# A wait on ScalarE's place in the order before each indirect send of GpSimd

## The chip, the cores and the metric

One Trainium2 chip, one core of it. The metric is the device time of one execution in microseconds (us); the time of a kernel is the median of its runs. Every profile shown is of one execution.

## The reference

The input x is 16 batches of 256 rows by 512 columns, ctx_2048 likewise. Four layers are added to x one after the other, each on a layer norm of x:

```python
x = x + _L0_xattn_ref(_layernorm(x), ctx_2048, ...)        # attention over 512 positions, latent 128, then norm, relu, projection
x = x + _L0_ffn_ref(_layernorm(x), W_base, b_base, ...)     # 512x512 matmul plus a rank-8 update of 2 of 8 experts
x = x + _L1_xattn_ref(_layernorm(x), ctx_2048, ctx_2048, gamma)   # 8 heads of 32 rows, 512x512 scores each
x = x + _L1_ffn_ref(_layernorm(x), router_weight, gate_proj, up_proj, down_proj)
```

The last layer is a mixture of 64 experts: for each of the 4096 rows, a softmax over 64 logits, the 8 largest, their weights normalized; each expert takes at most 256 rows (its slots, in order of row number), computes silu(x gate) * (x up), then down, and the weighted results are added to the rows.

## The kernel before

**Two phases.** The first runs through the 16 batches: the first attention and the first feed-forward layer ("prepare"), the 8-head attention ("chunks") and the routing ("dispatch"). The second runs through the 64 experts on the rows gathered for them.

**One order for five engines.** The first phase has no planner at run time. `schedule` gives every event a place on one axis, counted in slots: slot n is key chunk n of the 8-head attention. There are `BC` = 32 key chunks to a batch, 512 in all; a chunk is one head's 128 keys against 512 queries. Every engine gets its own list, sorted by place, and works through it in order. Events on different engines meet through semaphores alone, so an engine may run ahead of or behind the place on the axis.

- A **key chunk** n: TensorE multiplies `k_stack` with `q_stack` (L702), ScalarE takes the exponential into `p_t` (L968) and adds one to `free[n % 2]`, so that `free[n % 2] >= n // 2 + 1` says that ScalarE has done chunk n.
- A **score chunk** (L693) 20 slots ahead of it gives VectorE the maxima (L1222, `max_col`). When 16 of them are in, TensorE transposes `max_col` (L725) and the maxima go as extra rows into `q_stack`.
- **GpSimd's adds** (L1499): in every 16 slots, for chunks 16q+4 to 16q+7, `p_sum` is set to the sum of two `p_t`. An add waits for `free` of its chunk. ScalarE may write `p_t` four chunks later only after that add.
- **Prepare on GpSimd**: small ops between them. `lat_rstd` (L1471, L1473) is the inverse deviation of the latent norm; VectorE scales `theta` with it (L1139, L1143). `rstd`, `rstd2`, `rstd4` serve the layer norms.
- **Dispatch** of batch b: VectorE writes the normalized rows into `rows[b % 2]` (L1261) and the numbers of the slots into `slot_i[b % 2]` (L1320, semaphore `slots_ok`). Then GpSimd sends them: HALF * TOPK = 16 indirect DMAs (L1511), each of 128 rows to their slots in `slot_rows` in HBM. Before VectorE writes `rows[b % 2]` for batch b it waits until the sends of batch b-2 have landed (`sent`).

The 16 sends of batch b have the places 32(b+1) + 48 + 2 * place, so one every second slot, without a gap from batch to batch. Numbers that matter below, for batch 6: place 0 is slot 272, place 15 is slot 302; place 2 is slot 276, just before the adds of chunks 276 to 279 at slots 277 to 280; `lat_rstd` of batch 10 has slot 281. In GpSimd's list from slot 272: three sends, two adds, a send (place 3), two adds, a send (place 4), `lat_rstd`, two sends. At slot 302.25, right behind place 15, stands the small `rstd` of dispatch.

**Semaphore waits** go through the class `Waits`, which keeps the highest value that an engine has waited for on each semaphore and issues no second wait for what is already reached. A send waits for `slots_ok` and, once, for `slots_filled`:

```python
k, n = divmod(place, TOPK)
w.wait_ge(slots_ok, b + 1)
w.wait_ge(slots_filled, 16 * (NEXP + 1 + N_ZERO))
e.indirect_dma_start(
```

Of the kernel before, what the change touches and what calls it, by code (L numbers as in the profile page):

```python
# [66 lines left out]
              "top1": 43.75, "top2": 43.75, "place0": 44.5, "place1": 44.5, "place2": 46.5}  # L67
GPSIMD_OUT = {"rstd": 14.25, "send": 48}
SEND_STEP = 2
SYNC_OUT = {"out": 10}  # L70

TENSOR_TAIL = {"sums0": -4, "sums2": -3.5, "sums1": 0.25}
# [15 lines left out]
def schedule(dims, prepare, tail, maxima, dispatch, core):  # L88

    B, HALF, NHEAD, C = dims["B"], dims["HALF"], dims["NHEAD"], dims["T"] // P
    H4 = NHEAD // HALF
    QUAD, SLOTS = C * H4, NHEAD * C
    AHEAD = LEAD * H4
    out = []
    if "fill" in core:
        late = dims["NEXP"] - FIRST_FILLS
        out += [(prepare["k0"] - PREPARE, 0, ("fill", n)) for n in range(FIRST_FILLS)]
        out += [(FILL_FROM + n * FILL_SLOTS / late - PREPARE, 0, ("fill", FIRST_FILLS + n)) for n in range(late)]  # L100
    for n in range(B * SLOTS):
        if "key" in core:
            out.append((n, 0, ("key", n)))
        if "score" in core:
            out.append((n - AHEAD, 1, ("score", n)))
        if "add" in core and n // H4 % C == 1:
            out.append((n + 1, 2, ("add", n)))
        if "weighted" in core and n % H4 == 0:
            out.append((n + WEIGHTED, 2, ("pv", n // H4)))
    for quad in range(B * HALF):  # L110
        out += [(QUAD * (quad + 1) - AHEAD - 1 + o, 3, ("tail", quad, what)) for what, o in maxima.items()]
        out += [(QUAD * (quad + 1) + o, 3, ("tail", quad, what)) for what, o in tail.items()]
    for b in range(B):
        out += [(SLOTS * b - PREPARE + o, 4, ("prep", b, what)) for what, o in prepare.items()]
        for what, o in dispatch.items():
            for n in range(HALF * dims["TOPK"] if what == "send" else 1):
                out.append((SLOTS * (b + 1) + o + n * SEND_STEP, 5, ("disp", b, what, n)))
    return [(at, ev) for at, _, ev in sorted(out, key=lambda x: x[:2])]
# [22 lines left out]
def build(nc, a, out, out_odd, slots_dram, dims):  # L141
    B, HALF, T, L, NHEAD, DQ, NE, NEXP, CAP, TOPK, NRANK = (
        dims[k] for k in ("B", "HALF", "T", "L", "NHEAD", "DQ", "NE", "NEXP", "CAP", "TOPK", "NRANK"))
# [20 lines left out]
    BC = NHEAD * C  # L164
# [4 lines left out]
    gpsimd_order = schedule(dims, GPSIMD, {}, {}, GPSIMD_OUT, ("add",))  # L169
    sync_order = schedule(dims, SYNC, {}, SYNC_MAX, SYNC_OUT, ("fill",))  # L170

# [16 lines left out]
    with stack:  # L188
        def sem(name):
            return stack.enter_context(nc.semaphore(name))  # L190
# [8 lines left out]
        free = [sem(f"bank_free{i}") for i in range(8)]  # L199
# [1224 lines left out]
        def _(e):  # L1424
            w = Waits(e)

            def norm_rstd(m, r, done, off=None):
                e.tensor_scalar(r[:, :], m[:, :, 1], EPS, None, ALU.add).then_inc(pool_step, 1)
                w.wait_ge(pool_step, step.up())
                o = e.tensor_tensor(r[:, :], r[:, :], neg_half[:, :], ALU.pow)  # L1430
                if off is not None:
                    o.then_inc(pool_step, 1)
                    w.wait_ge(pool_step, step.up())
                    e.tensor_tensor(off[:, :], m[:, :, 0], r[:, :], ALU.mult).then_inc(pool_step, 1)
                    w.wait_ge(pool_step, step.up())
                    o = e.tensor_scalar(off[:, :], off[:, :], -1.0, None, ALU.mult)
                o.then_inc(done, 1)
# [64 lines left out]
            def dispatch(b, what, place=0):  # L1502
                if what == "rstd":
                    w.wait_ge(out_moments, 2 * b + 2)
                    w.wait_ge(rows_ok, 2 * b)
                    norm_rstd(row_mv4, row_rstd4, out_rstd_ok)
                elif what == "send":
                    k, n = divmod(place, TOPK)
                    w.wait_ge(slots_ok, b + 1)
                    w.wait_ge(slots_filled, 16 * (NEXP + 1 + N_ZERO))  # L1510
                    e.indirect_dma_start(  # L1511
                        out=slots_dram, in_=rows[b % 2][:, k, :], in_offset=None,
                        out_offset=bass.IndirectOffsetOnAxis(ap=slot_i[b % 2][:, k, n:n + 1].bitcast(U32), axis=0),
                        bounds_check=NSLOT - 1, oob_is_err=False).then_inc(sent[b % 2], 16)
# [22 lines left out]
            for _, ev in gpsimd_order:  # L1537
                if ev[0] == "prep":
                    prepare(ev[1], ev[2])
                elif ev[0] == "add":  # L1540
                    add_weights(ev[1])
                elif ev[0] == "disp":
                    dispatch(*ev[1:])
# [75 lines left out]
```

## Time and profile before

| | us |
|---|---|
| median of 3 runs | 1693.87 |
| lowest, highest | 1692.98, 1694.51 |
| the profiled execution, its own time | 1695.57 |
| its span in the profile | 1693.8 |

| engine | busy us | share of the span |
|---|---|---|
| TensorE (PE) | 1508.3 | 89% |
| VectorE (DVE) | 1279.5 | 76% |
| ScalarE (ACT) | 990.8 | 58% |
| GpSimd (POOL) | 803.4 | 47% |

The span holds two things that the time of a run has too, and the run's own time is 1.8 us longer. A share is a mean over stages: in the long middle of the first phase TensorE has little idle time, at the change from the first phase to the second it has much. PE, DVE, ACT and POOL are the engines' names in the rows; SP is SyncE, which issues the plain DMAs. L1511 is line 1511 of the kernel. "idle before <-releaser" in a row is the time that the engine stood idle before that instruction, and what ended it.

### The profile page before, as it was taken

To read this page: it belongs to the slowest core of one execution; us is meant where nothing else is said; L and a number is where in the kernel's file an instruction comes from. 1 tells how busy PE (TensorE), PEld (TensorE's weight loads), DVE (VectorE), ACT (ScalarE), POOL (GpSimd) and SP (SyncE) were. 2 spreads that over 40 slices of the span, in tenths; PEclk is the share of its full clock that TensorE was granted. 3 is DMA by queue.
4 is the path that set the end of the run, shared out by engine and by line. 5 is a ranking of instruction groups with operands and counts; after the bars stand their busy time and mean duration, and the time that the engine had idled before them with its cause. 6 is when DMAs were issued, how large, how long until landed. Compare 5 with 4: busy or idle time off the path is not lost. (4 is left out here: it accounts for less than half of the span.)

```text
span 1693.8 us, 25739 instructions
## 1 busy us (share of the span) xinstructions
PE 1508.3 (89%) x8528; PEld 977.2 (58%) x8528; DVE 1279.5 (76%) x2866; ACT 990.8 (58%) x1874; POOL 803.4 (47%) x893
## 2 busy tenths in 40 slices
PE   4689999999999999999999998816999999999970
PEld 2444444544544544544544543316999999999960
DVE  3376678778778788787787787436999999999950
ACT  3336656656656656656656654504767767767740
POOL 5122234555555555555556556772444444444440
PEclk9789999999999999999999998957999999999985
DMA  9968784645644534533433422126999999999969
GB/s 312 311 206 281 245 278 125 187 131 158 183 132 158 164 122 145 148 98 120 137 84 94 115 61 60 35 88 234 299 311 314 302 308 318 299 310 314 302 93 195
DMA packets 156099, 329.25 MB, mean 194 GB/s; under 512 B 28010, under 2 KB 38122, under 8 KB 154944
## 3 DMA queue, kind: packets, MB, share of 16 engines
q1 hardware_dynamic: 115968, 247.80, 44.5%
q0 software_dynamic: 40000, 79.82, 21.7%
q8 instruction: 68, 1.11, 0.3%
q14 instruction: 63, 0.52, 0.1%
HBM read 149.64 MB, written 173.21 MB: 191 GB/s over the span
## 5 line engine op out<-in xcount | busy, mean ns | idle before, releaser
L1222 DVE TENSOR_REDUCE max_col<-bank 128x1 f32<-128x512 f32 x512 | 340.5, 682 | 154.9 <-PE bank L693 154.6
L968 ACT ACTIVATE p_t<-bank 128x512 f32<-128x512 f32 x512 | 294.4, 597 | 218.8 <-PE bank L702 215.0
L1511 POOL DMA_INDIRECT slot_rows<-row,slot_i x256 | 267.2, 1044 | 103.9 <-issue 68.9
L702 PE MATMUL bank<-q_stack,k_stack 98*128 98x512 f32 x512 | 275.6, 540 | 9.9 <-ACT p_t L968 5.1
L1499 POOL TENSOR_TENSOR p_sum<-p_t 128x512 f32<-128x512 f32 x128 | 169.0, 1329 | 132.7 <-ACT p_t L968 131.2
L811 PE MATMUL bank<-x_slots_t_hi,gate_up_hi 128*128 128x256 f32 x768 | 228.3, 297 | 1.5 <-DVE x_slots_t_lo L1353 1.4
L813 PE MATMUL bank<-x_slots_t_lo,gate_up_hi 128*128 128x256 f32 x768 | 218.0, 284 | 0.0
L812 PE MATMUL bank<-x_slots_t_hi,gate_up_lo 128*128 128x256 f32 x768 | 217.7, 283 | 0.0
L693 PE MATMUL bank<-k_stack,q_stack 96*128 96x512 f32 x512 | 212.5, 416 | 5.4 <-DVE max_col L1222 5.0
L702 PEld LDWEIGHTS bank<-q_stack,k_stack 98*128 98x128 f32 x512 | 97.0, 190 | 195.6 <-issue 167.0
L1553 POOL DMA_INDIRECT out_rows<-y_slots,row_ids x64 | 102.1, 1595 | 155.9 <-ACT y_slots L1050 142.3
L1553 POOL DMA_INDIRECT out_rows_odd<-y_slots,row_ids x64 | 100.8, 1575 | 128.5 <-ACT y_slots L1050 119.1
L811 PEld LDWEIGHTS bank<-x_slots_t_hi,gate_up_hi 128*128 128x128 f32 x768 | 147.4, 192 | 4.6 <-DVE x_slots_t_lo L1353 1.8
L812 PEld LDWEIGHTS bank<-x_slots_t_hi,gate_up_lo 128*128 128x128 f32 x768 | 147.5, 192 | 2.3
L813 PEld LDWEIGHTS bank<-x_slots_t_lo,gate_up_hi 128*128 128x128 f32 x768 | 147.1, 192 | 0.0
L714 PE MATMUL bank<-p_t,v_t 128*32 128x512 f32 x1024 | 137.3, 608 | 0.2 <-DVE head_sb L1238 0.2
L1378 DVE TENSOR_TENSOR gate_up_lo<-gate_up,gate_up_hi 128x768 fp32r<-128x768 f32 x128 | 124.8, 976 | 12.7 <-ACT gate_up_hi L1059 11.3
L693 PEld LDWEIGHTS bank<-k_stack,q_stack 96*128 96x128 f32 x512 | 98.8, 193 | 54.4 <-issue 29.3
L671 PE MATMUL bank<-base_w,x_t 128*128 128x512 f32 x256 | 124.7, 599 | 0.0
L1050 ACT ACTIVATE y_slots<-bank,x_slots 128x512 f32<-128x512 f32 x128 | 88.0, 687 | 51.5 <-PE bank L832 51.5
L797 PE MATMUL bank<-ident,x_slots 128*128 128x128 f32 x512 | 77.9, 275 | 38.8 <-DMA x_slots<-slot_rows 38.8
L1059 ACT CAST gate_up_hi<-gate_up 128x768 fp32r<-128x768 f32 x128 | 106.1, 831 | 9.5 <-DMA gate_up<-in_gate_up 9.4
(187 smaller groups left out, 3072.7 us busy)
## 6 DMA issues: line engine op xcount, KB each, us to landing
gate_up<-in_gate_up SPq DMA_DIRECT2D x64, 768.0 KB, 8.0
slot_rows<-row SPq DMA_DIRECT2D x64, 577.0 KB, 9.0
x_slots<-slot_rows SPq DMA_DIRECT2D x64, 577.0 KB, 6.2
k_stack<-prob SPq DMA_DIRECT2D x192, 128.0 KB, 4.2
down<-in_down SPq DMA_DIRECT2D x64, 384.0 KB, 8.7
q_stack<-x_t SPq DMA_DIRECT2D x128, 128.0 KB, 2.7
out_rows_odd<-row SPq DMA_DIRECT2D x17, 512.0 KB, 6.0
x<-in_x SPq DMA_DIRECT2D x16, 512.0 KB, 4.0
```

The source lines that it names most:

```text
L693: e.matmul(psum[2 + n % 2][:, :], q_st[b % 2][0:SK, head, c * P:(c + 1) * P], k_st[b % 2][0:SK, head, :], start=True, stop=True).then_inc( ...
L702: e.matmul(psum[n % 2][:, :], k_st[b % 2][0:SKM, head, j * P:(j + 1) * P], q_st[b % 2][0:SKM, head, :], start=True, stop=True).then_inc(fu ...
L714: m = e.matmul(psum[4][h * DQ:(h + 1) * DQ, :], v_t[b % 2][:, j, head + h, :], p_t[step % 2][:, h, :], start=j == 0, stop=j == C - 1)
L811: e.matmul(dst, gu_hi[nw][:, c, cols], xt_hi[e_ % 2][:, c, :], start=c == 0, stop=False)
L812: e.matmul(dst, gu_lo[nw][:, c, cols], xt_hi[e_ % 2][:, c, :], start=False, stop=False)
L813: m = e.matmul(dst, gu_hi[nw][:, c, cols], xt_lo[e_ % 2][:, c, :], start=False, stop=c == C - 1)
L968: e.activation(p_t[step % 2][:, h, :], psum[n % 2][:, :], ACT.Exp, scale=SCALE).then_inc(free[n % 2], 1)
L1222: e.tensor_reduce(max_col[quad % 2][:, h, c:c + 1], psum[2 + n % 2][:, :], X, ALU.max, negate=True).then_inc(free[2 + n % 2], 1)
L1378: e.tensor_tensor(gu_lo[nw][:, cs, :], gu[i][:, cs, :], gu_hi[nw][:, cs, :].bitcast(F32), ALU.subtract).then_inc(gu_lo_ok, 1)
L1499: e.tensor_tensor(p_sum[:, h, :], p_t[(step - 1) % 2][:, h, :], p_t[step % 2][:, h, :], ALU.add).then_inc(p_sum_ok, 1)
L1511: e.indirect_dma_start(out=slots_dram, in_=rows[b % 2][:, k, :], in_offset=None, out_offset=bass.IndirectOffsetOnAxis(ap=slot_i[b % 2][:, ...
L1553: e.indirect_dma_start(out=out_odd if e_ % 2 else out, out_offset=bass.IndirectOffsetOnAxis(ap=row_ids[e_ % NI][:, q, :].bitcast(U32), axi ...
```

## The change

Each send gets one more wait: for ScalarE's key chunk one slot in front of the send's own place. Place p of batch b stands at slot 32(b+1) + 48 + 2p and waits for chunk 32(b+1) + 47 + 2p; where that is 512 or more there is no wait. In batch 6, places 0 to 15 wait for chunks 271, 273, ... 301. Order, data and every other wait stay.

```diff
 GPSIMD_OUT = {"rstd": 14.25, "send": 48}
 SEND_STEP = 2
+SEND_LAG = 1
 SYNC_OUT = {"out": 10}
...
                     k, n = divmod(place, TOPK)
                     w.wait_ge(slots_ok, b + 1)
                     w.wait_ge(slots_filled, 16 * (NEXP + 1 + N_ZERO))
+                    chunk = BC * (b + 1) + GPSIMD_OUT["send"] + SEND_STEP * place - SEND_LAG
+                    if chunk < B * BC:
+                        w.wait_ge(free[chunk % 2], chunk // 2 + 1)
                     e.indirect_dma_start(
                         out=slots_dram, in_=rows[b % 2][:, k, :], in_offset=None,
```

## Rows read from the trace of the kernel before

**Rows 1.** Window of one batch: busy us of PE, PEld, DVE, ACT, POOL; PEclk, DMA.

```profile
654.00:718.00 64.00, 62.13 (x318) 31.80 (x318) 51.08 (x128) 40.65 (x81) 36.11 (x42) 1.00 0.45 131
```

**Rows 2.** Waits from 100 to 1100 us: in total, times, longest.

```profile
PE bank L725 <- DVE max_col L1222: 18.6, 12, 1.6
...
DVE theta L1139 <- POOL lat_all L1473: 10.7, 12, 0.9
```

**Rows 3.** Timeline, one cycle from 645 to 674 us: start, duration, engine, line.

```profile
650.78 0.60 ACT L968 ACTIVATE p_t<-bank 128x512 f32<-128x512 f32 x1
...
651.83 0.72 POOL L1430 TENSOR_TENSOR row_rstd<-row_rstd,neg_half 128x2 f32<-128x2 f32 x1
...
654.03 0.17 DVE L1320 TENSOR_SCALAR slot_i<-slot 128x16 int32<-128x16 f32 x1
654.99 1.07 POOL L1511 DMA_INDIRECT slot_rows<-row,slot_i  x1 [2.44 <-DVE slot_i L1320]
...
656.87 0.72 DVE L1261 TENSOR_SCALAR row<-x,row_mv,row_rstd 128x512 f32<-128x512 f32 x1
...
657.65 0.98 POOL L1511 DMA_INDIRECT slot_rows<-row,slot_i  x1 [0.30 <-issue]
...
659.83 0.60 ACT L968 ACTIVATE p_t<-bank 128x512 f32<-128x512 f32 x1 [0.41 <-PE bank L702]
...
661.16 0.60 ACT L968 ACTIVATE p_t<-bank 128x512 f32<-128x512 f32 x1 [0.23 <-PE bank L702]
...
661.90 2.62 POOL L1499 TENSOR_TENSOR p_sum<-p_t 128x512 f32<-128x512 f32 x2 [3.27 <-ACT p_t L968]
...
663.33 1.74 DVE L1244 TENSOR_TENSOR x<-x,head_sb 128x512 f32<-128x512 f32 x1
...
664.66 1.27 POOL L1511 DMA_INDIRECT slot_rows<-row,slot_i  x1
...
665.95 2.52 POOL L1499 TENSOR_TENSOR p_sum<-p_t 128x512 f32<-128x512 f32 x2
...
668.64 1.00 POOL L1511 DMA_INDIRECT slot_rows<-row,slot_i  x1 [0.17 <-issue]
...
669.98 0.58 POOL L1473 TENSOR_TENSOR lat_all<-lat_all,neg_half 128x1 f32<-128x1 f32 x1
670.60 0.75 DVE L1139 SCALAR_TENSOR_TENSOR theta<-theta,lat_all,ln_gamma 128x512 f32<-128x512 f32 x1 [0.90 <-POOL lat_all L1473]
...
672.88 0.27 PE L725 MATMUL bank<-ident,max_col 128*16 128x128 f32 x1 [1.55 <-DVE max_col L1222]
```

**Rows 4.** Timeline, the same place in a batch before the first send.

```profile
222.12 0.19 POOL L1471 TENSOR_SCALAR lat_all<-lat_all 128x1 f32<-128x1 f32 x1 [0.63 <-DVE lat_all L1134]
...
225.42 0.27 PE L725 MATMUL bank<-ident,max_col 128*16 128x128 f32 x1
```

**Rows 5.** Timeline, the last two batches with chunks left, 1041 to 1088 us.

```profile
1042.63 2.36 ACT L968 ACTIVATE p_t<-bank 128x512 f32<-128x512 f32 x4 [0.57 <-PE bank L702]
...
1043.85 2.54 POOL L1499 TENSOR_TENSOR p_sum<-p_t 128x512 f32<-128x512 f32 x2
...
1049.23 0.60 ACT L968 ACTIVATE p_t<-bank 128x512 f32<-128x512 f32 x1 [0.26 <-POOL p_sum L1499]
...
1080.74 2.27 ACT L968 ACTIVATE p_t<-bank 128x512 f32<-128x512 f32 x4
...
1081.97 2.77 POOL L1499 TENSOR_TENSOR p_sum<-p_t 128x512 f32<-128x512 f32 x2 [0.52 <-ACT p_t L968]
...
1087.29 0.60 ACT L968 ACTIVATE p_t<-bank 128x512 f32<-128x512 f32 x1 [1.67 <-POOL p_sum L1499]
```

**Rows 6.** The chain that ended last, at the last send: start, length, what.

```profile
1149.19 2.27 DMA slot_rows<-row,slot_i
```

**Rows 7.** Timeline of TensorE around a fall of its clock.

```profile
208.07 0.47 PE L702 MATMUL bank<-q_stack,k_stack 98*128 98x512 f32 x1 [2.56 <-DMA q_stack<-max_lo]
```

**Rows 8.** Windows as in rows 1, just behind it.

```profile
210.00:212.00 2.00, 2.00 (x8) 1.16 (x4) 0.50 (x2) 1.25 (x3) 0.00 (x0) 0.50 1.03 383
```

## The prediction

> **What bounds the kernel now.** I read the windows first, then TensorE's waits, then the timeline of one batch on all engines, then the chain that ended last. The window of one batch [rows 1] shows TensorE busy 62.13 of 64.00 us at the full granted clock, 1.00: the first phase is bound by TensorE, and what it can lose or win lies in 1.87 us of idle time. The waits [rows 2] say where most of that is: L725, 1.55 us in each of 12 batches, behind VectorE; and VectorE's L1139 waited 12 times, 0.9 us each, for GpSimd's `lat_rstd`. The timeline [rows 3] joins the two. From 661.90 us on GpSimd runs without a gap of note: two adds, a send, two adds, a send, `lat_rstd`, done at 670.56. Only then do L1139 and its successor run on VectorE, then the last two `max_col`, and TensorE, which has been standing for 1.55 us, starts L725 at 672.88. A batch before the first send tests that [rows 4]: there `lat_rstd` is the one that waits (0.63 us for VectorE), and L725 starts with no idle time before it. So in the 12 batches the end of GpSimd's run sets TensorE's start, microsecond for microsecond, and the two sends inside the run are what TensorE pays for.
>
> The last part, chunks without prepare, has a second such place: ScalarE's exponential waits for an add, 1.67 us at 1087.29 [rows 5]. The end of the phase is a row of sends whose last landed 2.27 us after its start [rows 6]; their chunks would be 512 and more, so they get no wait.
>
> **The change, part by part.** Nothing is removed or moved in the order; waits are added. Of 256 sends, 217 have a chunk below 512. For 54 of them nothing is issued, since the add in front has waited for the same chunk (places 3, 4, 11 and 12); 163 waits remain. To see which of these bind I set each send's start in the trace against the end of the exponential it will wait for. Place 2 of batch 6 starts at 657.65, but its chunk, 275, ends at 659.83 + 0.60 = 660.43; the chunk of place 15 of batch 5, 269, ends at 651.38, when the ops behind that send already run [rows 3]. Too early for their chunk in this way are places 0, 1, 2, 10, 14 and 15, and place 9 by its wake-up alone; places 5 to 8 and 13 start 1.5 us or more after it. Batches 0 to 11 repeat this; 12 and 13 come by themselves below.
>
> What a late wait costs: a send that found GpSimd idle started 654.99 - 654.20 = 0.79 us after its releaser `slot_i` was done, and took 1.07 us [rows 3]. I take both for the new wait: from the chunk's end to the send's end 1.86 us, to the next instruction 1.88 us (an add follows a send after 0.02: 664.66 + 1.27 = 665.93, then 665.95).
>
> *Place 2, on the path.* New end: 660.43 + 1.88 = 662.31 us. The add behind it started at 661.90. Queued behind that add are the other adds, places 3 and 4 and `lat_rstd`, and VectorE, ScalarE (`theta` again) and TensorE wait for the last. So the whole run begins 0.41 us later. No gap inside the run can absorb it, and TensorE has no later idle time in the batch to give back.
>
> The run's length can change too, since one VectorE instruction runs against it. L1244 started at 663.33, just behind the second add, and took 1.74 us: it ended 0.55 us after that add's end (661.90 + 2.62 = 664.52, 665.07) [rows 3], and the send at 664.66 took 1.27 us where others take 1.00. With the run 0.41 us later, L1244 comes while the first add runs (662.31 to 663.6) and can go between the two. Then the send loses its extra 0.27 us, and the second add may be held by up to L1244's 0.55 us. Bounds for a cycle: 0.41 - 0.27 = 0.14 us where it does not hold the add, 0.41 - 0.27 + 0.55 = 0.69 us where it holds it fully. I take 0.5: the row where L1244 had to wait for an add's whole rest is nearer to the upper end.
>
> The Trainium skill ("SBUF — State Buffer", section "SBUF: two separate sides") says of this pair that a VectorE instruction with two SBUF inputs and a GpSimd instruction that reads SBUF exclude each other, the one that starts first keeping the port to its end. Row 663.33 agrees, L1244 ending only after the add. By that rule the second add would be held fully, the upper bound of the paragraph above.
>
> *Places 0, 1, 9, 10, 14.* Behind each stands only the next send, which waits longer, but for place 10. That one delays an add by under 1 us; ScalarE needs this add four chunks later, and the prepare op behind it waits for VectorE anyway. Cost 0; with that cover gone, under 1 us a cycle.
>
> *Place 15.* It now starts at 651.38 + 0.79 = 652.17 and ends at 653.24. Behind it stands dispatch's `rstd`, whose second op ended at 652.55 and will end near 654.3; VectorE wants it for L1261 at 656.87 [rows 3]. Covered by more than 2 us. L1261 also overwrites the rows that this send reads, so the send must have landed. From its start that leaves 4.7 us; the last send of all took 2.27 [rows 6]. I take 0; the bound is in the rivals.
>
> *The sums.* Places 2 of batches 0 to 11 lie before the 12 waits of L725: 12 x 0.5 = 6.0 us (1.7 to 8.3).
>
> The two batches behind them have no `lat_rstd`, but adds that ScalarE waits for [rows 5]. Batch 13: chunk 499 is the first of four at 1080.74, ends 1081.31, and the add that started at 1081.97 would start at 1081.31 + 1.88 = 1083.19, 1.2 later; the pair took 2.77 us there against 2.52 [rows 3], which I take to be VectorE's L1244 in its way, and gets 0.25 back. That add is in front of the 1.67 us wait: 1.0 us. Batch 12: chunk 467 ends 1043.22, the add goes from 1043.85 to 1045.10, 1.25 later; the exponential at 1049.23 waited 0.26 for such an add already, but no row says that TensorE wants its result at once. Between 0 and 1.25 I take 0.6. Together 1.6 us.
>
> The wait instructions themselves stand on a GpSimd that idles 28 of 64 us [rows 1]: 0. DMA: the same bytes, spread more evenly; SP's queue is untouched, and no row of the middle shows TensorE waiting for a transfer, so no gain.
>
> Sum 6.0 + 1.0 + 0.6 = 7.6 us on the profiled execution, 1695.57 (span 1693.8), 1703.2. That run stands 1.7 us above the median; on the median, 1693.87 + 7.6 = **1701.5 us**.
>
> **Rivals.**
>
> *L1244 holds the second add fully: slower still.* The cycle then costs 0.69 us, the sum is 8.3 + 1.6 = 9.9 us, 1703.8. It decides if the add behind L1244 ends 0.5 us later than two adds need; the rows show the reverse case alone, L1244 behind an add. The rule of the Trainium skill named above would make it so.
>
> *The wake-up is hidden: no change.* An add that waited for chunk 276 started 0.14 us after it (661.16 + 0.60, 661.90). If the send woke so fast, it would start at 660.57, end by 661.6 and be in time for 661.90; the sum is 0 in the cycles and the run stays at 1693.9 to 1695. The price decides from 0.40 us of wake-up on (661.90 - 660.43 - 1.07); the send at 654.99 needed 0.79, in all such cycles. Against it. Near it lies the forecast's own lower end: 0.14 us a cycle and 0 to 1.6 behind, 1695.6 to 1697.2.
>
> *Place 15 lands too late.* VectorE would wait at L1261 with `max_col` behind it. From 4.7 us from start to landing on it decides; sends in a crowd may need more than 2.27 us. At 7 us it costs VectorE 2.3 us, of which TensorE might see 1.5: with twelve, 18 us more, 1719. For it speaks that the send now falls among other transfers; against it that it is alone on its queue.
>
> *The longer idle time lowers TensorE's clock.* After 2.56 us of idle time at 205.5 to 208.07 the granted clock fell to 0.50 [rows 7, 8]. With 1.55 us at L725 it stayed at 1.00 [rows 1]; now that becomes about 2.1. If the clock fell for 3 us at each L725, each would cost 1.5 us more: 1701.5 + 18 = 1719.
>
> *A gain.* The bursts gone, L1244 and the end of its wait come 0.9 us earlier; TensorE waits nowhere for it as long as `lat_rstd` is later. I find no place for more than the 0.3 us of idle time left in a batch, 12 x 0.3: 1690.
>
> **How the numbers follow.** What a measurement of this kernel can tell from no change is about 0.2%, 3.4 us. Chances: the forecast's mechanism 0.70 (in it 0.2 for L1244 holding the add fully, and 0.06 below +3.4 us), hidden wake-up 0.13, place 15 late 0.07, the clock 0.05, a gain 0.05. Faster 0.05, same 0.13 + 0.06, rounded to 0.20, slower 0.75. The mechanism alone spans 1.7 to 8.3 plus 0 to 2.5 us: 1695.6 to 1704.7. The range for 8 in 10 reaches down to the hidden wake-up and a little above the upper end: 1694.0 to 1707.5.
>
> **What would show it.** Right: in the profile after, the send before the first add of each cycle starts 0.8 us after ScalarE's chunk, that add about 0.4 us later against it; L1139's wait grows from 0.90 to near 1.4, L725's from 1.55 to near 2.0 us, twelve times; L1261 waits for nothing; the place of the second phase and its length stay. Wrong: L725's wait as before (hidden wake-up), a wait of VectorE at L1261 for `slot_rows`, a granted clock below 1.00 in the middle, or a send that now takes longer in another place.

## The result, and the profile after

| | before | after |
|---|---|---|
| median, us | 1693.09 (8 runs) | 1705.86 (8 runs) |
| lowest, highest | 1691.97, 1695.14 | 1703.58, 1709.61 |
| profiled execution, own time and span | 1695.57, 1693.8 | 1708.07, 1706.3 |

The ratio is 1.0075 with a 95% interval of 1.0065 to 1.0086: 12.8 us slower. The forecast was 7.6 us slower. Lines above 70 stand one higher after the change: L726 is the L725 of before, L1140 is L1139, L1245 is L1244, L1500 the adds; the send is L1515.

The waits after (100 to 1100 us; total, times, longest), to set against [rows 2]:

```profile
POOL slot_rows L1515 <- ACT p_t L969: 177.4, 101, 6.6
...
PE bank L726 <- DVE max_col L1223: 20.1, 12, 3.1
...
DVE theta L1140 <- POOL lat_all L1474: 13.9, 12, 4.0
```

GpSimd now waits 101 times for ScalarE. The other two rows are a surprise: one of the 12 waits became 3.1 and 4.0 us, and the other eleven have kept their length, (20.1 - 3.1) / 11 = 1.55 us and (13.9 - 4.0) / 11 = 0.90 us. The window of batch 6 looks like [rows 1] too:

```profile
654.00:718.00 64.00, 62.12 (x318) 31.68 (x317) 51.00 (x127) 40.63 (x81) 36.10 (x43) 1.00 0.44 128
```

So the loss must be read otherwise: event by event. The start of L726 in one trace less the start of L725 in the other gives a difference that should be flat. It rises by 0.33 us in each cycle with sends, 0.19 in the first (the two events in front of batch 6's cycle stand at 608.94 and 648.89 us before, 608.65 and 648.60 after, both -0.29; the one behind it at 672.88 and 672.91, +0.03). In batch 7 it rises by 2.06 us (736.83, 738.92) and in the next 40 us by 1.64 (776.74, 780.47). From 992.51 (997.59 after) to the key chunk of 1087.94 us (1100.14 after) it goes from 5.08 to 12.20, and the last send starts 13.5 later (1149.19 in [rows 6], 1162.67). The sum is some 12 x 0.33 + (2.06 + 1.64 - 0.33) + 7.1 = 14.4 us, and 1.3 more in the last sends; the run was some 2 us ahead before the first send, and the second phase gets 1.0 back.

**A cycle.** The timeline of after, the place of [rows 3]:

```profile
659.66 0.60 ACT L969 ACTIVATE p_t<-bank 128x512 f32<-128x512 f32 x1 [0.41 <-PE bank L703]
...
661.03 0.97 POOL L1515 DMA_INDIRECT slot_rows<-row,slot_i  x1 [1.03 <-ACT p_t L969]
...
662.02 2.53 POOL L1500 TENSOR_TENSOR p_sum<-p_t 128x512 f32<-128x512 f32 x2
...
663.15 1.95 DVE L1245 TENSOR_TENSOR x<-x,head_sb 128x512 f32<-128x512 f32 x1
...
664.71 1.26 POOL L1515 DMA_INDIRECT slot_rows<-row,slot_i  x1 [0.17 <-issue]
...
665.76 0.19 PEld L694 LDWEIGHTS bank<-k_stack,q_stack 96*128 96x128 f32 x1 [0.45 <-DVE max_col L1223]
...
670.02 0.58 POOL L1474 TENSOR_TENSOR lat_all<-lat_all,neg_half 128x1 f32<-128x1 f32 x1
670.63 0.75 DVE L1140 SCALAR_TENSOR_TENSOR theta<-theta,lat_all,ln_gamma 128x512 f32<-128x512 f32 x1 [0.89 <-POOL lat_all L1474]
...
672.91 0.27 PE L726 MATMUL bank<-ident,max_col 128*16 128x128 f32 x1 [1.55 <-DVE max_col L1223]
```

Place 2 starts 661.03 - (659.66 + 0.60) = 0.77 us after its chunk and the add follows it at once. Relative to the chunk of this run the add starts 0.29 us later than before (662.02 - 659.66 = 2.36, before 661.90 - 659.83 = 2.07). L1245 comes at 663.15, while the first add runs, and ends at 665.10, 0.55 us behind the pair's end (664.55). Before, it came in the second add and also ended 0.55 us behind the pair. It did not get in between the adds, and it held up neither. The pair itself takes 2.53 us instead of 2.62, so that its end is 0.20 us later. VectorE is late by as much, its maxima too, and TensorE pays 0.21 us at L694 (a wait of 0.45 us, 0.24 in the kernel before).

The other 0.12 us of the cycle's 0.33 were lost before place 2, at place 14 of batch 5. Its send, late by its wait, now runs beside VectorE's L1277 (the L1276 of before):

```profile
645.70 0.99 POOL L1515 DMA_INDIRECT slot_rows<-row,slot_i  x1 [1.07 <-ACT p_t L969]
...
646.22 0.53 DVE L1277 TENSOR_SCALAR r_exp<-r_exp,r_inv 128x64 f32<-128x64 f32 x2
```

And before, where that send started at 645.09:

```profile
646.51 0.42 DVE L1276 TENSOR_SCALAR r_exp<-r_exp,r_inv 128x64 f32<-128x64 f32 x2
```

L1277 takes 0.11 us longer, and what follows on VectorE, ScalarE and TensorE (L623) is 0.12 us later. So it is in 11 of the 12 cycles; no place 14 stands in front of the first, and that one rises by 0.19 us alone. At the end GpSimd, VectorE and TensorE have all moved by the same amount, and that is why L1140 and L726 still wait 0.89 and 1.55 us.

**Batch 7.** After, from place 0 on:

```profile
720.64 1.08 POOL L1515 DMA_INDIRECT slot_rows<-row,slot_i  x1 [2.38 <-ACT p_t L969]
726.01 0.99 POOL L1515 DMA_INDIRECT slot_rows<-row,slot_i  x1 [4.29 <-issue]
727.30 0.98 POOL L1515 DMA_INDIRECT slot_rows<-row,slot_i  x1 [0.30 <-issue]
728.29 2.53 POOL L1500 TENSOR_TENSOR p_sum<-p_t 128x512 f32<-128x512 f32 x2
...
736.63 0.75 DVE L1140 SCALAR_TENSOR_TENSOR theta<-theta,lat_all,ln_gamma 128x512 f32<-128x512 f32 x1 [4.05 <-POOL lat_all L1474]
...
738.92 0.27 PE L726 MATMUL bank<-ident,max_col 128*16 128x128 f32 x1 [3.14 <-DVE max_col L1223]
```

And before:

```profile
722.19 0.98 POOL L1511 DMA_INDIRECT slot_rows<-row,slot_i  x1 [2.17 <-issue]
723.47 0.97 POOL L1511 DMA_INDIRECT slot_rows<-row,slot_i  x1 [0.30 <-issue]
725.85 2.62 POOL L1499 TENSOR_TENSOR p_sum<-p_t 128x512 f32<-128x512 f32 x2 [1.40 <-ACT p_t L968]
```

GpSimd's sequencer (the part that issues its instructions) stands 3.25 us inside the sending of place 1 in both traces: between two register instructions, 718.72 to 721.97 us before and 722.53 to 725.80 after. Before, GpSimd was ahead of its work, and the add still waited 1.40 us for its chunk. Now the stretch begins only when the wait for the chunk is over; the add comes 2.44 us later, and L726 waits 3.14 us. Behind that, TensorE's clock falls to its lower level (0.50, 1.2 GHz) for 3.4 us, which is the step of 1.64 us in the next 40 us:

```profile
736.00:740.00 4.00, 1.08 (x3) 0.48 (x4) 2.98 (x5) 0.88 (x2) 3.07 (x3) 0.92 0.35 133
740.00:744.00 4.00, 4.00 (x13) 1.12 (x13) 3.04 (x5) 0.00 (x0) 0.00 (x0) 0.66 0.21 77
```

**The last batches.** The chain of work that ended last (start, length, what), after:

```profile
1050.69 2.66 DVE x L1245
...
1069.83 2.67 DVE x L1245
...
1075.92 3.31 PE bank L756 x16
```

And before:

```profile
1045.41 1.53 DVE x L1244
...
1063.43 1.52 DVE x L1244
...
1067.46 1.77 PE bank L755 x16
```

In both, L1244 (L1245) lies on the chain: here VectorE, not TensorE, is short of time. It takes 1.13 and 1.15 us longer. The timeline says why:

```profile
1050.28 2.52 POOL L1500 TENSOR_TENSOR p_sum<-p_t 128x512 f32<-128x512 f32 x2
1050.61 2.74 DVE L1245 TENSOR_TENSOR x<-x,head_sb 128x512 f32<-128x512 f32 x1
...
1054.02 0.50 PE L694 MATMUL bank<-k_stack,q_stack 96*128 96x512 f32 x1 [1.89 <-DVE max_col L1223]
```

The pair started late, L1245 came 0.33 us into its first add, and waited through both. Before, it came in the second add ([rows 5] has the pair at 1043.85; L1244 started 1.48 us after it):

```profile
1045.33 1.62 DVE L1244 TENSOR_TENSOR x<-x,head_sb 128x512 f32<-128x512 f32 x1
```

TensorE then stands for 1.89 us, before for 0.76. After the second such place its clock falls for 10 us, where it was 1.00 before:

```profile
1072.00:1076.00 4.00, 2.84 (x11) 2.39 (x12) 3.12 (x6) 1.68 (x4) 3.78 (x3) 0.73 0.37 131
1076.00:1080.00 4.00, 4.00 (x20) 3.24 (x23) 1.35 (x4) 0.28 (x2) 1.97 (x2) 0.50 0.02 2
1080.00:1084.00 4.00, 4.00 (x19) 1.04 (x11) 2.15 (x10) 1.74 (x6) 0.47 (x1) 0.50 0.01 4
```

L756 on the chain then takes 3.31 us instead of 1.77. Of the 7.1 us, 2.3 are TensorE's longer waits at L694 in the two places and 3.8 the lower clock behind them; 0.9 come at the last key chunks, where ScalarE waits for GpSimd's adds.

### The profile page after: what moved, and what is told of

It is laid out like the page before. It is cut to its first block and busy times, and to the rows that moved or that the text cites. A ratio compares the mean times of both kernels' runs of the same rounds, so it can differ in the third digit from the quotient of the medians.

```text
span 1706.3 us, 25725 instructions
## 1 busy us (share of the span) xinstructions
PE 1518.3 (89%) x8528; PEld 978.6 (57%) x8528; DVE 1282.8 (75%) x2866; ACT 991.0 (58%) x1874; POOL 806.1 (47%) x893
## 5 line engine op out<-in xcount | busy, mean ns | idle before, releaser
L1515 POOL DMA_INDIRECT slot_rows<-row,slot_i x256 | 268.6, 1049 | 235.5 <-ACT p_t L969 179.3
L694 PE MATMUL bank<-k_stack,q_stack 96*128 96x512 f32 x512 | 212.9, 417 | 7.9 <-DVE max_col L1223 7.5
L1500 POOL TENSOR_TENSOR p_sum<-p_t 128x512 f32<-128x512 f32 x128 | 168.6, 1333 | 75.8 <-ACT p_t L969 74.8
L694 PEld LDWEIGHTS bank<-k_stack,q_stack 96*128 96x128 f32 x512 | 99.2, 194 | 58.0 <-issue 29.3
```

The costliest lines, as they stand in the source:

```text
L694: e.matmul(psum[2 + n % 2][:, :], q_st[b % 2][0:SK, head, c * P:(c + 1) * P], k_st[b % 2][0:SK, head, :], start=True, stop=True).then_inc( ...
L1500: e.tensor_tensor(p_sum[:, h, :], p_t[(step - 1) % 2][:, h, :], p_t[step % 2][:, h, :], ALU.add).then_inc(p_sum_ok, 1)
L1515: e.indirect_dma_start(out=slots_dram, in_=rows[b % 2][:, k, :], in_offset=None, out_offset=bass.IndirectOffsetOnAxis(ap=slot_i[b % 2][:, ...
```

## The experiments

The theory from these traces: three separate losses, (a) a late place 2 in each cycle, (b) the 3.25 us stretch of batch 7, (c) late adds in the last batches that make L1245 wait through two of them, with the clock behind (b) and (c). All experiments ran on other chips, where the kernel before takes 1688.3 to 1688.9 us, so ratios and steps are compared, not times. "Cycle" is the step of L726 per cycle, "batch 7" the two steps there, "last batches" the growth from the L726 that stood at 992.51 us in the kernel before to its key chunk of 1087.94 us. All are differences to the first trace of before, worked out from starts.

| kernel | us over before | ratio (95%) | cycle | batch 7 | last batches |
|---|---|---|---|---|---|
| the change, first trace | +12.8 | 1.0075 (1.0065 to 1.0086) | 0.33 | 2.06 + 1.64 | 7.1 |
| the change again | +14.1 | 1.0090 (1.0075 to 1.0105) | 0.32 | 2.06 + 1.62 | 6.2 |
| no wait at place 2 | +12.1 | 1.0068 (1.0053 to 1.0082) | 0.02 | 2.06 + 1.62 | 6.9 |
| wait at place 2 only | +7.0 | 1.0048 (1.0035 to 1.0061) | 0.21 | 0.20 + 0.03 | 3.5 |
| batches 0 to 11 only | +8.5 | 1.0050 (1.0037 to 1.0063) | 0.32 | 2.06 + 1.64 | 0.0 |
| batches 12 and 13 only | +6.3 | 1.0043 (1.0027 to 1.0058) | 0.00 | 0.0 | 6.7 |
| no wait at batch 7, place 1 | +8.8 | 1.0052 (1.0039 to 1.0065) | 0.32 | 0.31 + 0.03 | 6.1 |
| lag 3 | -0.5 | 0.9996 (0.9987 to 1.0005) | -0.06 | -0.10 + 0.03 | 0.0 |
| lag -1 | +121.9 | 1.0713 (1.0698 to 1.0728) | 5.4 + 4 | 5.5 + 3.5 | 11.1 |
| send between the adds, last batches | +9.0 | 1.0055 (1.0042 to 1.0068) | 0.34 | 2.07 + 1.54 | 1.8 |
| place 4 behind lat_rstd, no waits | -11.5 | 0.9933 (0.9919 to 0.9946) | -0.98 | -1.00 + 0.02 | 0.0 |
| places 3 and 4 behind, no waits | -19.1 | 0.9889 (0.9874 to 0.9904) | -1.51 | -1.53 + 0.04 | -1.2 |
| the same, with the waits | -4.1 | 0.9975 (0.9966 to 0.9984) | -1.18 | -0.15 + 0.04 | 10.1 |

**The change again**, unaltered, as the measure for the rest.

> The change itself once more, on the chip of the other runs, as their measure: 12 to 13 us over the kernel before, steps of 0.33 us a cycle, 2 us at batch 7. Whether the clock falls after its waits may differ from the first profile, and with it where up to four times 1.6 us appear.

14.1 us, with the same steps. The sum of the three, 12 x 0.32 + (2.06 + 1.62 - 0.33) + 6.2 = 13.4 us, accounts for it.

**No wait at place 2.**

```diff
-                    if chunk < B * BC:
+                    if chunk < B * BC and place != 2:
```

> The change, but place 2 of every batch, the send in front of the adds, keeps no wait of its own; the other 15 places keep theirs. Theory: the loss of 12.8 us has three parts: place 2 makes the adds late in 12 cycles (0.33 us each, about 4 us), it makes the adds of batches 12 and 13 late, with the fall of TensorE's clock behind them (about 6 to 7 us), and a 3.25 us stretch inside the send at place 1 of batch 7 now stands behind that send's wait (about 3.5 us). Only the third is left here: 1696.7 us (1694.5 to 1699). In the trace the adds at 661.9 start as in the kernel before. Rival one, every wait costs something on its own (overhead or transfers spread in time): 15 of 16 of the loss are left, 1705. Rival two, place 15 is what costs: nothing changes, 1705.9.

(a) is confirmed: 0.02 us a cycle. Place 14's 0.12 us is still in it, and the rest of the cycle gives 0.10 back, 0.07 of it because the pair takes 2.55 us instead of 2.62. But the time fell far less than expected, for two reasons. The last batches still lose 6.9 us: place 1 of batch 12 waits too. It starts at 1043.62 us, 0.78 us after its own chunk's end (1042.84), takes 1.18 us, and the adds come 0.5 us late without place 2 waiting for anything (L1245 takes 2.07 us); 18 us on, place 10 does the same (its add 1.15 us later than before against this run's chunks, L1245 2.76 us long). I had given places 1 and 10 a cost of 0. The second reason is in this trace alone: at batch 6, after the same 1.55 us of idle time as always, the granted clock fell.

```profile
669.05 0.27 PE L726 MATMUL bank<-ident,max_col 128*16 128x128 f32 x1 [1.55 <-DVE max_col L1223]
```

```profile
669.00:673.00 4.00, 3.94 (x9) 1.29 (x13) 2.36 (x5) 0.26 (x1) 0.72 (x1) 0.57 0.43 156
```

That cost 1.82 us (710.82 against 712.84, after 669.05 against 672.88). In no other trace did the clock fall there, with a wait of the same length: a fall after a wait of this size is possible, not certain. It may be part of why runs with the waits scatter more (1703.6 to 1709.6) than runs without (1692.0 to 1695.1); that is not shown.

**Wait at place 2 only.**

```diff
-                    if chunk < B * BC:
+                    if chunk < B * BC and place == 2:
```

> The mirror: only place 2 waits, the other 15 places run as in the kernel before. Theory: the 12 cycles (about 4 us) and the last two batches (6 to 7 us) stay, the stretch at place 1 of batch 7 is hidden again: 1703 us (1699 to 1705). Rival one, a cost of every wait: 1694. Rival two, place 15: 1693.1, as before.

The middle as expected in kind: (b) is gone, 0.21 us a cycle instead of 0.33. 7.0 us, in the lower part of what was expected: the last batches lose 3.5, not 6 to 7, since place 10 does its part there. The missing 0.12 us of a cycle is place 14's, which does not wait here: L1277 takes 0.42 us again in every cycle.

**Batches 0 to 11, and 12 and 13.** The condition `b < 12`, and `b >= 12`.

> The waits for the sends of batches 0 to 11 alone; batches 12 and 13 send as before. Theory: 12 times 0.33 us and batch 7's 3.5 us are left, the last two batches' 6 to 7 us are gone: 1700.5 us (1698.5 to 1702.5). Rival, the clock and the crowd at the end make it whatever the middle does (the middle alone costs nothing): 1693 to 1695. If the forecast of 6.0 us for the 12 cycles was right as it stood and batch 7 adds nothing: 1699.1, so that only the trace (the steps of L726, cycle by cycle) tells these two apart.

> The complement of the run with batches 0 to 11: only the sends of batches 12 and 13 wait (25 waits at most). Theory: the middle is as in the kernel before, step by step; in the last batches the adds start 0.5 to 1.3 us later, VectorE's L1245 then comes during the first of two adds and is held through both, TensorE waits for its maxima and loses clock behind that. 4 to 8 us over the kernel before, 2 to 3 of them at the adds of chunk 468. If the parts add up, this run's loss and the 8.5 us of the first twelve batches give some 13 us. Rival, the losses overlap or the end of the phase absorbs them: under 2 us.

The losses are separate and add up: 8.5 + 6.3 = 14.8 us against the change's 14.1, and each half's steps are those of the change in its own part and flat in the other. The 8.5 are above the middle of what was expected; the steps give 12 x 0.32 + 3.4 = 7.2, inside the interval (6.2 to 10.6).

**No wait at place 1 of batch 7**, one wait less of 163.

```diff
-                    if chunk < B * BC:
+                    if chunk < B * BC and (b, place) != (7, 1):
```

> The change without the wait of one single send, place 1 of batch 7 (the send inside which GpSimd stood 3.25 us, in the kernel before too, but there ahead of time). Theory: the stretch lies again in time in which GpSimd has nothing to do, place 2 and the adds of that batch start as in the other batches, and 3.4 us come back: 1702.4 us (1701 to 1704). In the trace L726 of that cycle steps by 0.33 us, not 2.06, and TensorE's clock stays at 1.00 behind it. Rival, the long stretch is itself a result of the waits or moves to another send: as the change, 1705.9.

```profile
719.78 0.98 POOL L1515 DMA_INDIRECT slot_rows<-row,slot_i  x1 [2.16 <-issue]
721.17 0.97 POOL L1515 DMA_INDIRECT slot_rows<-row,slot_i  x1 [0.42 <-issue]
722.16 2.52 POOL L1500 TENSOR_TENSOR p_sum<-p_t 128x512 f32<-128x512 f32 x2
```

The stretch is ahead of the chunk again ("2.16 <-issue", as before the change), and L726's steps there are 0.31 and 0.03. (b) is shown: 14.1 - 8.8 = 5.3 us between the medians, against 3.35 by the steps; the two were timed on different chips.

**Lag 3.**

```diff
-SEND_LAG = 1
+SEND_LAG = 3
```

> The change with SEND_LAG = 3: each send waits for the chunk three slots in front of its place. Theory: the loss comes from sends that end after the time at which the next add could start, not from having waits. Place 2 is then released before chunk 274's end plus 0.8 us, over 1 us ahead of the add, place 1 of batch 7 gets its 3.25 us stretch done in time, and in the last batches the adds start as before. About the time before: 0 to 2 us over it (ratio 1.000 to 1.001). Rival, waits cost as such, or TensorE's clock falls because sends are spread: +8 to +13 us as with the change.

No difference, and the steps are flat from the first send to the last batches. The waits as such, the spread of the sends and their number cost nothing that these runs can tell (-2.2 to +0.8 us).

**Lag -1.**

```diff
-SEND_LAG = 1
+SEND_LAG = -1
```

> The dose turned up: SEND_LAG = -1, each send waits for the chunk one slot behind its own place. Theory: place 2 is woken two chunks (2.6 us) later than in the change, the adds start some 3 us later than in the kernel before, and each of the 12 cycles costs about 2.9 us instead of 0.33; TensorE's idle time at L726 is then over 4 us, and the granted clock falls behind it in most cycles (1.6 us each). 12 x 2.9 = 35, up to 12 x 1.6 = 19 of clock, and 10 to 20 in the last batches: 45 to 75 us over the kernel before. Rival, the loss is in the last batches and the clock alone, and the cycles cost little: under 25 us.

121.9 us, twice what was expected. The waits of this trace (100 to 1180 us):

```profile
DVE theta L1140 <- POOL lat_all L1474: 54.9, 12, 4.6
...
PE bank L726 <- DVE max_col L1223: 36.0, 12, 3.2
...
DVE row L1262 <- DMA slot_rows<-row,slot_i: 32.1, 12, 4.5
```

The steps are 5.4 and 3.5 to 4.6 us in turn (once 9.1). Of the second, TensorE's idle time is only 1.0 us more than before; most of the rest is the clock, which falls at every wait of L726 of about 3.1 us, for 3.4 or 6.8 us. From 270 to 1000 us it stands at its lower level for about 60 us, which at half speed is some 30 us of the loss (an estimate); 19 at most were expected. Left out of the estimate was that L1262 now waits 12 times for place 15 of two batches earlier to land, 2.7 us each. That is the prediction's rival "place 15 lands too late"; at the change's dose it occurs once, near the end (3.5 us). The experiment shows that lateness is what costs, not how much of it each mechanism takes.

**A send between the adds in the last batches**, on top of the change.

```diff
+                late = -0.5 if what == "send" and b >= 12 and n in (3, 11) else 0
-                out.append((SLOTS * (b + 1) + o + n * SEND_STEP, 5, ("disp", b, what, n)))
+                out.append((SLOTS * (b + 1) + o + n * SEND_STEP + late, 5, ("disp", b, what, n)))
```

> The change, with places 3 and 11 of batches 12 and 13 moved between the first two adds of their group (half a slot earlier), so that no two adds stand back to back where L1245 comes. Theory: L1245 was held through two adds because nothing stood between them; now it gets its turn while the send runs, takes under 2 us instead of 2.7, TensorE's L694 waits about 1 us less there, and without that idle time the clock stays up more often: 2 to 6 us less than the change. Rival, L1245's length doesn't matter for the end, the later adds do: no gain, or a loss of about 1 us since the second add now comes a send later.

```profile
1047.85 1.30 POOL L1501 TENSOR_TENSOR p_sum<-p_t 128x512 f32<-128x512 f32 x1
1048.18 1.52 DVE L1246 TENSOR_TENSOR x<-x,head_sb 128x512 f32<-128x512 f32 x1
1049.31 1.26 POOL L1516 DMA_INDIRECT slot_rows<-row,slot_i  x1 [0.17 <-issue]
...
1050.36 0.50 PE L695 MATMUL bank<-k_stack,q_stack 96*128 96x512 f32 x1 [0.68 <-DVE max_col L1224]
```

The first add is as late as before (1.2 us), L1246 (the L1245 of the change) comes 0.33 us into it as before, and takes 1.52 us instead of 2.74. TensorE waits 0.68 us instead of 1.89, the clock stays at 1.00 from 1040 to 1088 us, and the last batches lose 1.8 us instead of 6.2, 1.4 of it at the last key chunks; 9.0 us over the kernel before instead of 14.1. The second add, now a send later, costs little. This settles (c): 4.4 of the 6.2 us came from L1245 waiting through two adds, and from the clock behind it. The trace alone shows less of the gain: its clock falls once more behind these batches (for 6.8 us from 1091.6), and its last send starts 7.0 us later than in the kernel before, against 8.0 in the change again. It is the slowest of the five executions; the 5.1 us rest on the medians.

**Sends behind lat_rstd**, on the kernel before, without the change's waits: place 4 alone, then places 3 and 4.

```diff
+                late = {4: 1.25}.get(n, 0) if what == "send" else 0
-                out.append((SLOTS * (b + 1) + o + n * SEND_STEP, 5, ("disp", b, what, n)))
+                out.append((SLOTS * (b + 1) + o + n * SEND_STEP + late, 5, ("disp", b, what, n)))
```

The second has `{3: 3.25, 4: 1.5}`.

> The kernel before, without the change's waits, with one send of 16 moved in GpSimd's order: place 4, which stands between the last add and lat_rstd, goes right behind lat_rstd (slot 281.25 of batch 6 instead of 280). Theory (the prediction's own: the end of GpSimd's run sets TensorE's start): lat_rstd is done 1.2 us earlier, L725's wait of 1.55 us falls to about 0.35 in 12 cycles: 14 us less than the kernel before (10 to 15; ratio 0.991 to 0.994). Rival, something else sets L725 (VectorE's own work): no change.

> As the run beside it, but place 3 too goes behind lat_rstd, so that the four adds stand back to back. If VectorE's L1244 gets in between two adds, lat_rstd is done 2.3 us earlier and the whole wait of L725 goes: 18 us less than the kernel before. Theory from the last batches of the change (there L1245 took 2.7 us, the rest of both adds): L1244 is held until the fourth add ends, 2.5 us longer than before, VectorE is late with the latent sums and the maxima, and most of the gain is lost: between 6 us less and 20 us more than the kernel before, and in the trace L1244 takes over 4 us.

Both beat both kernels: 11.5 and 19.1 us under the kernel before, the first as expected, the second as its more hopeful case. The two sends inside GpSimd's run were what TensorE paid for. My fear for the second did not come true in the cycles, and the timeline shows why:

```profile
645.55 2.62 POOL L1500 TENSOR_TENSOR p_sum<-p_t 128x512 f32<-128x512 f32 x2 [3.29 <-ACT p_t L969]
...
646.98 1.73 DVE L1245 TENSOR_TENSOR x<-x,head_sb 128x512 f32<-128x512 f32 x1
...
648.49 2.60 POOL L1500 TENSOR_TENSOR p_sum<-p_t 128x512 f32<-128x512 f32 x2 [0.32 <-ACT p_t L969]
...
651.71 0.19 POOL L1472 TENSOR_SCALAR lat_all<-lat_all 128x1 f32<-128x1 f32 x1 [0.63 <-DVE lat_all L1135]
```

The third add waits 0.32 us for its chunk, so the four do not stand back to back, and L1245 gets in. `lat_rstd` now waits for VectorE, as in [rows 4]: the wait for `max_col` at L726 (the L725 of before) is gone.

**The same with the waits.** Both edits together.

> The change on top of the order with places 3 and 4 behind lat_rstd, in which lat_rstd waits 0.63 us for VectorE. Theory: with half a microsecond of cover behind the adds, place 2's 0.3 us a cycle costs nothing any more in 12 cycles; batch 7's stretch still costs 1.5 to 3.5 us and the last batches 5 to 8, so 7 to 11 us over the run without the waits (-18.8), that is 8 to 12 us under the kernel before. Rival, the cost of a cycle is not a matter of cover: 12 to 13 us over it, 6 under the kernel before.

This expectation failed both ways: 15 us over the run without the waits, in the medians. A cycle still costs 1.51 - 1.18 = 0.33 us, cover or no cover. The cover was behind the adds, and the loss lies in front of it: 0.12 us at place 14, and 0.21 us on the path from the first pair's end through L1245 and VectorE's maxima to TensorE. Nothing covers that. And in the last batches there is now a true row of four adds:

```profile
1025.06 4.94 POOL L1501 TENSOR_TENSOR p_sum<-p_t 128x512 f32<-128x512 f32 x4
1025.40 5.16 DVE L1246 TENSOR_TENSOR x<-x,head_sb 128x512 f32<-128x512 f32 x1
...
1031.22 0.80 PE L695 MATMUL bank<-k_stack,q_stack 96*128 96x512 f32 x1 [4.30 <-DVE max_col L1224]
```

L1246 came 0.34 us into the first and waited through all four: 5.16 us, against 2.74 for two and 1.52 for one.

## Why the prediction was right in its direction, and where its sum failed

**Place 2, the terms that held.** The wake-up (0.77 to 0.79 us after the chunk), the add right behind the send, a late run of GpSimd twelve times, no cost of the wait instructions, no gain from spreading the sends: all as written, and the run without a wait at place 2 takes the cycles' loss to 0.02 us. A cycle was put at 0.5 us and costs 0.33: 12 x 0.33 = 4.0 us against 6.0, inside the bounds of 0.14 to 0.69. Only 0.21 of the 0.33 are place 2's; the 0.12 of place 14 was put at 0, since "behind each stands only the next send". Behind it stands that send alone, but beside it VectorE works.

**The step on L1244 failed in its working.** "With the run 0.41 us later, L1244 comes while the first add runs and can go between the two": it came there, and did not go between. It ended behind the pair as before. So the send kept its extra 0.27 us (1.26) and the second add was not held (the pair took 2.53): neither bound's mechanism. What was left is the later start, 0.29 us (0.41 were forecast; the send took 0.97 us, not 1.07), less the 0.09 us that the pair ran shorter. The Trainium skill ("SBUF — State Buffer", section "SBUF: two separate sides") has the instruction that starts first keep the port to its end. That a waiting VectorE instruction gets no turn between two GpSimd instructions that follow one another is what these traces add; the rival that drew on that section, L1244 holding the second add, did not occur.

**The sign to look for was wrong.** "L1139's wait grows from 0.90 to near 1.4, L725's from 1.55 to near 2.0 us": both stayed, since by then VectorE and the maxima are late by the same 0.33 us. A cycle got longer without any listed wait of GpSimd's successors getting longer.

**Place 1 of batch 7 was missed.** "Behind each stands only the next send, which waits longer" counted place 1 at a normal 1 us. The trace of before showed the send at 722.19 with 2.17 us of "issue" in front of it. Its price was nothing while GpSimd was ahead; the wait took that away: 3.4 us, of which the clock takes 1.64.

**Batches 12 and 13 were the mis-sized term.** 1.6 us were forecast, from adds that ScalarE waits for; 6 to 7 were lost. The step looked at the adds' successors alone. Their neighbour on VectorE, L1244, is on the chain in this stretch, and its length depends on which of two adds it meets. Places 1 and 10, given 0, act here too. The part that the step did see, an add in front of ScalarE's last exponentials, was about right: 1.0 us forecast for batch 13, 0.9 and 1.2 in the change's two traces. Part of the loss is the rival "longer idle time lowers TensorE's clock", which I had placed at L725 with a chance of 0.05; it came at batch 7 and in the last batches instead.

Of the rivals, the hidden wake-up fell (place 2 starts 0.77 us after its chunk), place 15 landing late shows once near the end and twelve times at the larger dose only, and a gain from the waits was found nowhere.

So the direction is the prediction's own, while the nearness of the total, 12.8 us against 7.6, is in part luck. What its mechanisms gave is 12 x 0.21 + 0.9 = 3.4 us, under half of the forecast; the other three quarters of the loss came from what its sum had put at nothing.

## What to carry to other kernels

When a wait makes an engine late, look not only at who needs its result but also at who shares its path to memory: an instruction that meets the first of two back-to-back neighbours instead of the second may wait through both. Being ahead of time is also a cover: what an engine does slowly now and then is free until a new wait makes it happen on time. And when every engine on a path is late by the same amount, no wait in the list grows; compare starts event by event instead.

## What the runs showed of the hardware

A VectorE addition with two inputs in SBUF that came 0.33 us into a GpSimd addition took 1.52 us when one such addition stood there, 2.74 with two and 5.16 with four, each time ending 0.55 us behind the last: no turn between instructions that follow each other without a gap, while a gap of 0.32 us or a send in between let it in. VectorE's L1277 took 0.53 us instead of 0.42 where a send had started 0.52 us before it; where one had started 0.12 us before it (646.39, in the kernel before) it took 0.42. Why stays open. GpSimd's sequencer stood 3.25 us inside the issue of place 1 of batch 7, with and without the waits; the trace before has a like row 112 sends later (1.95 us of "issue" in front of place 1 of batch 14). What it does there stays open. After a wait of 1.55 us at L726 TensorE's granted clock fell once and stayed up in all other cases seen; at the waits of 3.14 us there it fell in every trace that has them.
